# One block for constants and plan, run lengths by a multiplying scan, and the first sixteen gathers issued from the plan

## The chip, the cores and the metric

The kernel runs on one core of a Trainium2 chip. The metric is the time of one execution on the device in microseconds; less is better. The kernel before took 4607.9 us in the median of three runs (4600.47 to 4623.24).

A core has five engines, each with its own queue of instructions: PE (TensorE, matmuls and transposes), DVE (VectorE), ACT (ScalarE), POOL (GpSimd) and SP (SyncE, which here only issues DMAs). They wait for one another by semaphores.

## What is computed

A graph of 100000 nodes with 128 features each and 50000 edges, sorted by destination, goes through four layers with a residual each:

```python
edge_index = jnp.stack([src, dst])
h = relu(layernorm(x)); x = x + L0(h)   # two mean convolutions, each with W_conv, W_lin and two biases
h = relu(layernorm(x)); x = x + L1(h)   # filters from edge_attr_20 and edge_weight, summed by dst, two dense layers
h = relu(layernorm(x)); x = x + L2(h)   # edge_weight * h[src], summed by dst, then W and b
h = relu(layernorm(x)); x = x + L3(h)   # degree-normalised sum over edges and self loops
```

The part that matters here is the first convolution of L0: for every node the mean of h[src] over its incoming edges, times W_conv0, plus h times W_lin0. A mean needs, for each edge, one over the number of edges with the same destination.

## The kernel before

The edges are cut into blocks of 128 (390 full blocks and a rest), the nodes into tiles of 128; a round handles two edge blocks (B = 2) and four node tiles (T = 4), and there are 196 rounds (STEPS). Before any round runs, the kernel lays constants and a plan in SBUF.

`build` (from L2089) runs a list of passes, each inside `one_pass`, which ends with a block in which POOL clears the pass's semaphores; every engine meets at that barrier. In order: `load_constants`, `plan_pass`, `clear_tables` (does nothing on the path taken), `first_pass`, `second_pass` and the later layers. Two paths are compiled, "sorted" and "general"; the plan writes two flags to `paths`, and each pass reads them when it starts. The sorted path is the one taken.

`load_constants` (L125). SP loads nine weight matrices, nine biases spread over all partitions, and five small things (23 DMAs, L158 to L165). POOL makes the identity, a triangle, zeros and an index column. PE waits for all loads, then transposes each matrix into the same PSUM bank, one at a time, and DVE copies each out before the next (L189, L197). DVE then adds bias pairs and splits five biases into three bf16 parts each, in a chain of nine operations on three partitions (L209 to L217).

`plan_pass` (L1055). POOL fills seven tiles, among them the key rows' margins, then SP loads 18 pieces: the destinations of each block as a row with 128 neighbours before and after it (`key_rows`, three times 128 columns for four groups of blocks), sources twice and edge weights. DVE converts them and compares tile starts with block starts; PE counts these into `ps_c`. DVE then finds run lengths: with H = 384 columns it marks where a key differs from its neighbour, multiplies the mark by the column number, and carries the largest on with a scan of (max, max), once forwards and once backwards; the inverse of the sum is `share`. Only after `share` is done does DVE copy out the transposed columns `key_col`, `src_col`, `weight_col`, `add_col`, `share_col` (L1158), for which PE transposes rows in turn through two PSUM banks. After that come b0 and last from the counts (L1165), three tests for the path (L1168 to L1175), `at_block` (L1179, eight comparisons), the slots (L1183 to L1186), two products on PE that give `place` (L1218, L1190), and the flags (L1192 to L1196). A `Chain` (`link`) makes DVE wait for its own last operation after nearly each.

`first_pass` (L1304) is a software pipeline. `Rounds.run` writes its stages with a lag each: in round r a stage handles item r minus its lag. POOL gathers the source rows of both blocks of item e from x by indirect DMA into one of eight slots of `stage` (L1368), two rounds ahead, and from item 8 on waits until the relu of item e - 8 has freed the slot; it also adds halves of the statistics (L1377, L1378). DVE measures rows (bn_stats, L1393 for edges, L1398 for nodes, whose items come eight rounds behind the edges), computes variance, inverse and offset, makes the selection matrix (L1295) and copies results out (L1440). ACT applies root, relu and two PSUM copies (L1457, L1465, L1468, L1478, L1482, L1487). PE transposes, multiplies by W_conv0 and sums each node tile (L1502, L1505, L1513, L1525, L1527). SP loads node rows (L1277), stores results and clears another table (L1351); the first eight loads and the clears are behind no wait of their own.

In this pass POOL's order is written out straight, and its gather is:

```python
def gather(e, s):
    if known(e, 8):
        pool.wait_ge(s_relu, e - 7)
    for q in range(B):
        pool.indirect_dma_start(out=stage[:, s, q, :], ...src_col[:, e * B + q:e * B + q + 1]...).then_inc(s_got[s], 16)
...
rounds.run_straight(((-2, gather, STEPS), (1, add_halves, NORMS)))
```

Of the kernel before, what the change touches and what calls it, by code (L numbers as in the profile page):

```python
# [10 lines left out]
P = 128  # L11
N, D = 100000, 128
E, R = 50000, 20
W = D + 4
# [108 lines left out]


def load_constants(k, a):  # L125


    nc = k.nc
    mats = ["L0_gnn_W_conv0", "L0_gnn_W_lin0", "L0_gnn_W_conv1", "L0_gnn_W_lin1", "L1_gnn_W_in2f",
            "L1_gnn_W_f2", "L1_gnn_W_o1", "L1_gnn_W_o2", "L2_gnn_W"]  # L130
    rows = ["L0_gnn_b_conv0", "L0_gnn_b_lin0", "L0_gnn_b_conv1", "L0_gnn_b_lin1", "L1_gnn_b_in2f",
            "L1_gnn_b_f2", "L1_gnn_b_o1", "L1_gnn_b_o2", "L2_gnn_b"]
    k.ident, k.tri = k.sb("ident", [P, P]), k.sb("tri", [P, P])
    k.spare_i, k.spare = k.sb("spare_i", [P, 1], I32), k.sb("spare", [P, 1])
    k.eps, k.turn = k.sb("eps", [P, 1]), k.sb("turn", [P, 1])
    k.zeros = k.sb("zeros", [P, J, W])
    k.wt, k.bias = k.sb("wt", [P, len(mats), P]), k.sb("bias", [P, len(rows) + 2, D])
    k.f1, k.f1_t = k.sb("f1", [P, R]), k.sb("f1_t", [R, P])
    k.f1_bias = k.sb("f1_bias", [P, 1])
    k.o1_bias = k.sb("o1_bias", [P, 1])  # L140
    k.ones3, k.bias3 = k.sb("ones3", [3, P], BF16), k.sb("bias3", [3, 5, D], BF16)
    k.conv_bias, parts = k.sb("conv_bias", [P, 1]), k.own("conv_bias_parts", [P, 2])
    k.raw = k.own("raw", [P, len(mats), P])
    part, rest3 = k.own("part", [3, 3, 5, D], BF16), k.own("rest3", [3, 2, 5, D])
    s_third = k.sem("s_third")
    s_const, s_load, s_pe, s_sum = k.sem("s_const"), k.sem("s_load"), k.sem("s_pe"), k.sem("s_sum")
    psw = k.ps_a
    k.B3 = {m: k.bias3[:, n, :] for n, m in enumerate(rows[4:9])}
    k.W = {m: k.wt[:, n, :] for n, m in enumerate(mats)}
    k.B = {m: k.bias[:, n, :] for n, m in enumerate(rows)}  # L150
    k.B["L0_0"], k.B["L0_1"] = k.bias[:, len(rows), :], k.bias[:, len(rows) + 1, :]
    n_mats = len(mats)

    with nc.Block() as block:
        @block.sync
        def _(sp):
            for n, m in enumerate(mats):
                sp.dma_start(k.raw[:, n, :], a[m]).then_inc(s_load, 16)  # L158
# [2010 lines left out]
```

## Time and profile before

| what | value |
|---|---|
| median of three runs | 4607.9 us |
| lowest, highest | 4600.47, 4623.24 us |
| the profiled execution | 4599.42 us |
| its span | 4597.7 us, 128506 instructions |
| mean granted clock of PE | 0.947 |
| PE busy | 4061.1 us (88%) |
| DVE busy | 3657.5 us (80%) |
| ACT busy | 3192.4 us (69%) |
| POOL busy | 3174.0 us (69%) |
| HBM read, written | 550.85 MB, 351.47 MB |

The times of rows are microseconds from the start of the span unless marked ns. A timeline row gives the start, the time from start to end, the engine, the line of the kernel, the operation, output and inputs, how many instructions are merged in the row, and in brackets the idle time of the engine just before it with what ended it. SPq marks a DMA being issued by SP, not its transfer. "issue" means that nothing the profile shows was waited for. The granted clock is a share of 2.4 GHz, so 0.50 is the lower level of 1.2 GHz.

### The profile page before, as it was taken

To read this page: it belongs to the slowest core of one execution; us is meant where nothing else is said; L and a number is where in the kernel's file an instruction comes from. 1 tells how busy PE (TensorE), PEld (TensorE's weight loads), DVE (VectorE), ACT (ScalarE), POOL (GpSimd) and SP (SyncE) were. 2 spreads that over 40 slices of the span, in tenths; PEclk is the share of its full clock that TensorE was granted. 3 is DMA by queue.
4 is the path that set the end of the run, shared out by engine and by line. 5 is a ranking of instruction groups with operands and counts; after the bars stand their busy time and mean duration, and the time that the engine had idled before them with its cause. 6 is when DMAs were issued, how large, how long until landed. Compare 5 with 4: busy or idle time off the path is not lost. (4 is left out here: it accounts for less than half of the span.)

```text
span 4597.7 us, 128506 instructions
## 1 busy us (share of the span) xinstructions
PE 4061.1 (88%) x29274; PEld 3468.3 (75%) x29275; DVE 3657.5 (80%) x12393; ACT 3192.4 (69%) x9458; POOL 3174.0 (69%) x3407
## 2 busy tenths in 40 slices
PE   2799999899999969888888887999779999879998
PEld 1799999899999967666666665666557777758887
DVE  5799999656666547777777777999879999958887
ACT  0799999644343327666666657999757777678886
POOL 0777777377777746888888874444488888477774
PEclk8799999999999988999989988999989999989999
DMA  1677777689999865556665559999958888879997
GB/s 42 187 247 244 246 244 245 185 236 273 267 270 266 259 182 92 92 92 93 93 92 92 93 79 235 300 300 299 249 119 207 206 206 206 194 194 251 251 247 195
DMA packets 1528950, 904.42 MB, mean 197 GB/s; under 512 B 142413, under 2 KB 1472368, under 8 KB 1528792
## 3 DMA queue, kind: packets, MB, share of 16 engines
q1 hardware_dynamic: 1409623, 745.99, 58.4%
q0 software_dynamic: 119168, 156.70, 20.0%
q8 instruction: 53, 0.87, 0.1%
q14 instruction: 106, 0.86, 0.1%
HBM read 550.85 MB, written 351.47 MB: 196 GB/s over the span
## 5 line engine op out<-in xcount | busy, mean ns | idle before, releaser
L1295 DVE TENSOR_TENSOR select<-lane,place 128x1024 f32<-128x1024 f32 x784 | 954.4, 1218 | 19.7 <-PEq L118 15.0
L635 POOL DMA_INDIRECT sums<-summed,sidx x392 | 645.3, 1646 | 126.5 <-issue 118.5
L1368 POOL DMA_INDIRECT stage<-x,src_col x392 | 442.6, 1129 | 279.7 <-ACT h L1468 140.3
L1801 POOL DMA_INDIRECT stage<-table,src_col x392 | 476.1, 1215 | 100.4 <-issue 100.3
L1638 POOL DMA_INDIRECT stage<-table,src_col x392 | 393.5, 1004 | 152.8 <-issue 147.3
L2021 POOL DMA_INDIRECT stage<-table,src_col x392 | 404.7, 1032 | 131.1 <-issue 129.0
L1527 PE MATMUL ps_c<-ring,select 128*128 x3136 | 479.4, 275 | 0.0
L1736 PE MATMUL ps_c<-ring,select 128*128 x3136 | 478.3, 275 | 0.0
L944 POOL TENSOR_TENSOR x<-x,bias 128x512 f32<-128x512 f32 x196 | 255.3, 1303 | 289.8 <-POOLq L58 289.8
L2085 PEld LDWEIGHTS ps_c<-ring,select 128*128 128x128 f32 x3136 | 382.2, 192 | 94.3 <-issue 94.3
L1692 ACT ACTIVATE ring<-ps_sum,share_col 128x128 f32 (+1 forms) x392 | 122.5, 364 | 432.1 <-PE ps_sum L1722 425.5
L1527 PEld LDWEIGHTS ps_c<-ring,select 128*128 128x128 f32 x3136 | 414.4, 192 | 0.0
L1736 PEld LDWEIGHTS ps_c<-ring,select 128*128 128x128 f32 x3136 | 413.2, 192 | 0.0
L1974 PE MATMUL ps_c<-ring,select 128*128 x3136 | 404.5, 282 | 0.9 <-DVE select L1295 0.9
L1974 PEld LDWEIGHTS ps_c<-ring,select 128*128 128x128 f32 x3136 | 367.1, 192 | 45.6 <-issue 45.6
L2085 PE MATMUL ps_c<-ring,select 128*128 x3136 | 382.8, 275 | 0.0
L1667 DVE TENSOR_TENSOR y<-ps_c,res 128x512 f32<-128x512 f32 x196 | 135.6, 692 | 304.3 <-PE ps_c L1736 303.6
L763 ACT ACTIVATE h<-rows,shift,rstd 128x128 f32<-128x128 f32 x392 | 171.8, 485 | 258.1 <-DVE shift L666 258.1
L2063 ACT ACTIVATE h<-node_x 128x128 f32<-128x128 f32 x784 | 319.9, 479 | 2.8 <-PE ps_c L2085 2.8
L1468 ACT ACTIVATE h<-node_x,shift,rstd 128x128 f32<-128x128 f32 x784 | 320.5, 481 | 0.0
L1734 PE MATMUL ps_c<-wt,h_t 128*128 128x128 f32 x1568 | 307.1, 278 | 7.4 <-ACT ring L1692 3.5
L2041 DVE SCALAR_TENSOR_TENSOR y<-ps_c,node_x 128x128 f32<-128x128 f32 x784 | 220.8, 345 | 113.3 <-PE ps_c L2085 106.8
(256 smaller groups left out, 11685.1 us busy)
## 6 DMA issues: line engine op xcount, KB each, us to landing
table<-y SPq DMA_DIRECT2D x390, 264.0 KB
node_x<-table SPq DMA_DIRECT2D x390, 264.0 KB, 4.0
table<-y SPq DMA_DIRECT2D x390, 256.0 KB, 3.2
sums<-zeros SPq DMA_DIRECT2D x195, 264.0 KB
agg<-sums SPq DMA_DIRECT2D x195, 264.0 KB
node_x<-x SPq DMA_DIRECT2D x195, 256.0 KB, 3.0
node_x<-table SPq DMA_DIRECT2D x195, 256.0 KB
res<-x SPq DMA_DIRECT2D x195, 256.0 KB
```

The source lines that it names most:

```text
L635: pool.indirect_dma_start(out=sums, out_offset=bass.IndirectOffsetOnAxis(ap=sidx[:, s, q:q + 1], axis=0), in_=summed[:, s, q, :], in_offse ...
L1295: return v.tensor_tensor(select[:, slot, :, :], k.lane[:, :].unsqueeze(1).to_broadcast([P, T * B, P]), k.place[:, bass.ds(i * T * B, T * B ...
L1368: pool.indirect_dma_start(out=stage[:, s, q, :], out_offset=None, in_=table, in_offset=bass.IndirectOffsetOnAxis(ap=k.src_col[:, e * B + q ...
L1468: made = sc.activation(h[:, s % 2, j, :], x[:, (s - A) % 8, j, :], ACT.Relu, bias=shift[:, s, B + j:B + j + 1], scale=rstd[:, s, B + j:B + ...
L1527: last = t.matmul(where[:, j, :], select[:, s % 4, j * B + q, :], ring[:, bass.ds(places[j * B + q], D)], start=False, stop=(q == B - 1))
L1638: pool.indirect_dma_start(out=stage[:, s, q, :], out_offset=None, in_=table, in_offset=bass.IndirectOffsetOnAxis(ap=k.src_col[:, e * B + q ...
L1736: last = t.matmul(where[:, j, :], select[:, s % 4, j * B + q, :], ring[:, bass.ds(places[j * B + q], D)], start=False, stop=(q == B - 1))
L1801: pool.indirect_dma_start(out=stage[:, s, q, :], out_offset=None, in_=table, in_offset=bass.IndirectOffsetOnAxis(ap=k.src_col[:, e * B + q ...
L1974: last = t.matmul(where[:, j, :], select[:, s % 4, j * B + q, :], ring[:, bass.ds(places[j * B + q], D)], start=False, stop=(q == B - 1 an ...
L2021: pool.indirect_dma_start(out=stage[:, s, q, :], out_offset=None, in_=table, in_offset=bass.IndirectOffsetOnAxis(ap=k.src_col[:, e * B + q ...
L2063: made = sc.activation(h[:, s % 4, j, :], x[:, s, j, 0:D], ACT.Relu, bias=x[:, s, j, AUX + 2:AUX + 3], scale=x[:, s, j, AUX + 1:AUX + 2])
L2085: last = t.matmul(where[:, j, :], select[:, s % 4, j * B + q, :], ring[:, bass.ds(places[j * B + q], D)], start=False, stop=(q == B - 1 an ...
```

## The change

The passes `load_constants` and `plan_pass` become one, `prepare`; what lasts is allocated by `constants` ahead of it.

- Order of loads: POOL first fills the key rows' margins; SP loads the key rows behind that alone, with a semaphore of their own, then sources (both uses), weights, and last the 23 constants. DVE fills two of the tiles that POOL filled.
- Order of DVE: counts, b0, `src_col`, `key_col`, `at_block`, `last`, run lengths, tests, slots, `place`, the other columns, the last three operations on the biases, flags. `link` is dropped at a few places.
- Run lengths: one comparison of neighbours (1 where equal), then scans with (multiply, add) over 255 columns on each side: the state becomes state * like + 1, which counts the run up to and from each edge. The column numbers `at`, two comparisons and two products go.
- Constants: PE transposes four matrices into one bank at a time and ACT copies them out in three steps (four instructions). POOL adds bias pairs and makes the three parts of the split; DVE does the last three operations on them.
- Gathers: as soon as `src_col` is there, POOL issues the gathers of items 0 to 7 (16 indirect DMAs) in `prepare`, into `stage`, which is now allocated outside of the first pass. `first_pass` starts with item 8. At the end of its part POOL waits for those gathers.
- PE transposes weights, sources and share after the products for `place` and the constants, partly into `ps_c`.

The diff, cut to its core:

```diff
@@ build
-        with k.one_pass():
-            load_constants(k, a)
-        with k.one_pass():
-            plan_pass(k, a)
-        with k.one_pass():
-            clear_tables(k, sums)
-
-        with k.one_pass():
-            first_pass(k, a, "t0", x, tables[0], sums[2])
+        constants(k)
+        got0 = [k.lasting_sem(f"t0_got{s}") for s in range(8)]
+        with nc.sbuf_tensor("stage0", [P, 8, B, D], FP32) as stage0:
+            with k.one_pass():
+                prepare(k, a, stage0, got0)
+            with k.one_pass():
+                clear_tables(k, sums)
+
+            with k.one_pass():
+                first_pass(k, a, "t0", x, tables[0], sums[2], stage0, got0)
@@ prepare, SP
+            sp.wait_ge(s_around, 2)
+            rows_of(around[:, :, here], dst, s_key_in)
...
+            sp.wait_ge(s_set, 3)
+            rows_of(srow, a["src"], s_src_in)
+            rows_of(arow, a["src"], s_add_in)
+            rows_of(wrow, a["edge_weight"], s_weight_in)
+            for n, m in enumerate(mats):
+                sp.dma_start(raw[:, n, :], a[m]).then_inc(s_const_in, 16)
...
@@ prepare, POOL
+            pool.memset(around[:, :, P:H], BIG).then_inc(s_around, 1)
+            pool.memset(around[:, :, 0:P], -1).then_inc(s_around, 1)
...
+            pool.wait_ge(s_column, 1)
+            for e in range(EARLY):
+                for q in range(B):
+                    pool.indirect_dma_start(out=stage[:, e, q, :], out_offset=None, in_=a["x"],
+                                            in_offset=bass.IndirectOffsetOnAxis(ap=k.src_col[:, e * B + q:e * B + q + 1], axis=0)).then_inc(s_got[e], 16)
+            pool.wait_ge(s_const_in, 16 * n_loads)
+            whole = k.bias[0:3, 4:9, :]
+            p.tensor_copy(part3[:, 0, :, :], whole).then_inc(s_third, 1)
+            p.tensor_tensor(k.conv_bias[:, :], parts[:, 0:1], parts[:, 1:2], ALU.add).then_inc(s_bias, 1)
...
+            pool.wait_ge(s_third, 4)
+            p.tensor_copy(part3[:, 2, :, :], rest3[:, 1, :, :]).then_inc(s_third, 1)
+            for e in range(EARLY):
+                pool.wait_ge(s_got[e], 16 * B)
@@ prepare, DVE
+            link(v.tensor_tensor(like[:, :, 1:H], around_f[:, :, 1:H], around_f[:, :, 0:H - 1], ALU.is_equal))
+
+            dve.wait_ge(s_counted, 1)
+            link(v.tensor_scalar(b0[:, :], psc[:, 0:TILES], -1.0, 0.0, ALU.add, ALU.max))
+            dve.wait_ge(s_turned, 1)
+            v.tensor_copy(k.src_col[:, :], psb[:, 0:C * P]).then_inc(s_column, 1)
+            dve.wait_ge(s_turned, 2)
+            v.tensor_copy(key_col[:, :], psa[:, 0:C * P]).then_inc(s_column, 1)
...
+            for c in range(C):
+                v.tensor_tensor_scan(upto[:, c, 1:2 * P], like[:, c, 1:2 * P], once[:, 1:2 * P], 1.0, ALU.mult, ALU.add)
+                link(v.tensor_tensor_scan(onward[:, c, 2 * P - 2::-1], like[:, c, H - 1:P:-1], once[:, 1:2 * P], 1.0, ALU.mult, ALU.add))
+            link(v.tensor_tensor(share[:, :, :], upto[:, :, P:2 * P], onward[:, :, 0:P], ALU.add))
+            link(v.tensor_scalar(share[:, :, :], share[:, :, :], -1.0, None, ALU.add))
+            v.reciprocal(share[:, :, :], share[:, :, :]).then_inc(s_share, 1)
...
-            link(v.memset(edge[:, :, 0:1], 0.0))
-            link(v.tensor_tensor(edge[:, :, 1:H], around_f[:, :, 1:H], around_f[:, :, 0:H - 1], ALU.not_equal))
-            link(v.tensor_tensor(edge[:, :, :], edge[:, :, :], at[:, :, :], ALU.mult))
-            for c in range(C):
-                link(v.tensor_tensor_scan(begin[:, c, :], edge[:, c, :], edge[:, c, :], 0.0, ALU.max, ALU.max))
...
+            dve.wait_ge(s_third, 5)
+            link(v.tensor_scalar(rest3[:, 0, :, :], part3[:, 0, :, :], k.ident[0:3, 0:1], None, ALU.mult))
...
+            dve.wait_ge(s_totals, 1)
@@ prepare, ACT
+            for n in range(2):
+                act.wait_ge(s_mats, n + 1)
+                sc.activation(k.wt[:, 4 * n:4 * n + 4, :].rearrange("p m n -> p (m n)"), k.ps_sum[:, 1, :], ACT.Copy).then_inc(s_kept, 1)
...
@@ first_pass, POOL
             def gather(e, s):
-                if known(e, 8):
-                    pool.wait_ge(s_relu, e - 7)
+                if e < EARLY:
+                    return
+                pool.wait_ge(s_relu, e - 7)
```

## Rows read from the trace of the kernel before

**Rows 1.** Busy time by stretch: stretch, length, engines (instructions), clock, DMA share, GB/s.

```profile
140.00:160.00 20.00, 13.41 (x52) 10.39 (x51) 15.21 (x87) 16.18 (x48) 16.61 (x29) 0.50 0.39 113
...
200.00:300.00 100.00, 100.00 (x902) 100.00 (x901) 95.77 (x370) 95.71 (x266) 69.74 (x105) 1.00 0.79 245
```

**Rows 2.** Timeline, end of the constants and start of the plan.

```profile
27.33 0.87 DVE L217 SCALAR_TENSOR_TENSOR bias<-part,ident,rest 3x640 bf16<-3x640 bf16 x1
29.28 0.95 POOL L1103 MEMSET key_rows<- 128x1024 int32 x1 [26.50 <-POOLq L118]
```

**Rows 3.** Timeline, the plan's first and last load issue and DVE's start.

```profile
32.46 0.38 SPq L1088 DMA_DIRECT2D key_rows<-dst  x1
...
39.77 0.25 SPq L1098 DMA_DIRECT2D key_rows<-dst  x1
43.29 0.96 DVE L1130 CAST around_f<-key_rows 128x1536 f32<-128x1536 int32 x1 [4.59 <-DMA key_rows<-dst]
```

**Rows 4.** Timeline of DVE in the plan.

```profile
48.69 1.75 DVE L1142 TENSOR_TENSOR edge<-around_f 128x1532 f32<-128x1532 f32 x1
...
52.27 3.94 DVE L1145 TENSOR_TENSOR_SCAN begin<-edge 128x384 f32<-128x384 f32 x4
...
66.10 3.35 DVE L1154 RECIPROCAL share<-share 128x512 f32<-128x512 f32 x1
...
69.91 0.67 DVE L1158 CAST src_col<-ps_b 128x512 int32<-128x512 f32 x1
...
76.49 0.97 DVE L1168 TENSOR_TENSOR last<-last,b 128x784 f32<-128x784 f32 x1
...
83.33 4.39 DVE L1179 TENSOR_SCALAR at_block<-b,part 128x784 f32<-128x784 f32 x8
...
94.84 0.97 DVE L1190 TENSOR_TENSOR place<-ps_a,tile_no 128x784 f32<-128x784 f32 x1 [2.43 <-PE ps_a L1218]
...
101.86 0.14 DVE L1196 CAST paths<-total 1x1 int32<-1x1 f32 x1
```

**Rows 5.** Timeline of PE in the plan: the counts, the first product for place.

```profile
46.67 2.78 PE L1206 MATMUL ps_c<-starts_after,ones_h 128*128 128x512 bf16 x8 [25.12 <-DVE starts_after L1133]
...
87.78 6.95 PE L1218 MATMUL ps_a<-at_block,around_f 128*128 128x512 f32 x16 [14.71 <-DVE at_block L1179]
```

**Rows 6.** Timeline of the first pass's start, by engine, until the first node relu.

```profile
106.12 1.28 ACT L1457 ACT_TABLE_LOAD   x1 [106.12 <-PEq L118]
...
110.25 1.15 POOL L1368 DMA_INDIRECT stage<-x,src_col  x1 [75.42 <-issue]
...
111.70 0.94 POOL L1368 DMA_INDIRECT stage<-x,src_col  x1 [0.30 <-issue]
...
117.77 0.49 DVE L1393 BATCH_NORM_STATS2 stats<-stage 128x6 f32<-128x128 f32 x2 [11.19 <-DMA stage<-x,src_col]
...
126.60 0.88 ACT L1465 ACTIVATE plain<-stage,shift,rstd 128x128 f32<-128x128 f32 x2 [2.79 <-DVE shift L1429]
...
134.32 0.17 DVE L1414 TENSOR_TENSOR var<-square,inner 128x6 f32<-128x6 f32 x1 [1.62 <-POOL both L1378]
...
137.92 0.85 DVE L1398 BATCH_NORM_STATS2 stats<-node_x 128x6 f32<-128x128 f32 x4
...
149.41 1.63 ACT L1468 ACTIVATE h<-node_x,shift,rstd 128x128 f32<-128x128 f32 x4
```

**Rows 7.** Timeline, starts of the second pass and of the last pass.

```profile
901.07 1.28 ACT L1682 ACT_TABLE_LOAD   x1 [11.09 <-PEq L118]
...
901.77 1.49 POOL L1638 DMA_INDIRECT stage<-table,src_col  x1 [33.53 <-issue]
...
4027.78 3.50 DVE L1295 TENSOR_TENSOR select<-lane,place 128x1024 f32<-128x1024 f32 x3 [9.18 <-PEq L118]
...
4030.15 1.95 POOL L2021 DMA_INDIRECT stage<-table,src_col  x1 [0.30 <-issue]
```

**Rows 8.** One line's instructions: ns min/median/max, first to last start; form.

```profile
L944 POOL TENSOR_TENSOR x<-x,bias x196: 1265/1277/1771, 2783.6 to 3309.1; 128x512 f32<-128x512 f32 x196
```

More of the change, by code:

```diff
@@ L1049 @@
 BIG = 1 << 20
-def plan_pass(k, a):
-    nc = k.nc
-    s_load, s_set, s_rows, s_tp, s_col = (k.sem(f"plan_{x}") for x in ("load", "set", "rows", "tp", "col"))
-    s_link, s_first, s_before, s_place, s_flags = (k.sem(f"plan_{x}") for x in ("link", "first", "before", "place", "flags"))
+EARLY = 8
+MATS = ["L0_gnn_W_conv0", "L0_gnn_W_lin0", "L0_gnn_W_conv1", "L0_gnn_W_lin1", "L1_gnn_W_in2f",
+        "L1_gnn_W_f2", "L1_gnn_W_o1", "L1_gnn_W_o2", "L2_gnn_W"]
+ROWS = ["L0_gnn_b_conv0", "L0_gnn_b_lin0", "L0_gnn_b_conv1", "L0_gnn_b_lin1", "L1_gnn_b_in2f",
+        "L1_gnn_b_f2", "L1_gnn_b_o1", "L1_gnn_b_o2", "L2_gnn_b"]
@@ new lines, in prepare @@
+def prepare(k, a, stage, s_got):
+    nc = k.nc
+    mats, rows = MATS, ROWS
+    n_mats, n_loads = len(mats), len(mats) + len(rows) + 5
+    s_around, s_ident, s_iota, s_set = (k.sem(f"plan_{x}") for x in ("around", "ident", "iota", "set"))
+    s_key_in, s_src_in, s_weight_in, s_add_in, s_const_in = (k.sem(f"plan_{x}_in") for x in ("key", "src", "weight", "add", "const"))
+    s_float, s_starts, s_counted, s_read, s_turned, s_column = (k.sem(f"plan_{x}") for x in ("float", "starts", "counted", "read", "turned", "column"))
+    s_flags, s_place, s_placed, s_share, s_mats, s_kept = (k.sem(f"plan_{x}") for x in ("flags", "place", "placed", "share", "mats", "kept"))
+    s_link, s_bias, s_third, s_total, s_totals = (k.sem(f"plan_{x}") for x in ("link", "bias", "third", "total", "totals"))
@@ new lines, in _ @@
+            v.tensor_copy(k.src_col[:, :], psb[:, 0:C * P]).then_inc(s_column, 1)
+            dve.wait_ge(s_turned, 2)
+            v.tensor_copy(key_col[:, :], psa[:, 0:C * P]).then_inc(s_column, 1)
+            for c in range(C):
+                for q in range(B):
+                    made = v.tensor_scalar(at_block[:, c, q, :], b0[:, :], part[:, c:c + 1], float(-q), ALU.subtract, ALU.is_equal)
+            made.then_inc(s_flags, 1)
+            v.tensor_scalar(last[:, :], psc[:, 1:TILES + 1], -1.0, 0.0, ALU.add, ALU.max).then_inc(s_read, 1)
@@ L1152, in _ @@
-            link(v.tensor_tensor(share[:, :, :], begin[:, :, here], finish[:, :, here], ALU.add))
-            link(v.tensor_scalar(share[:, :, :], share[:, :, :], -1.0, float(H), ALU.mult, ALU.add))
-            v.reciprocal(share[:, :, :], share[:, :, :]).then_inc(s_col, 1)
-            for n, tile in enumerate((key_col, k.src_col, k.weight_col, k.add_col, k.share_col)):
-                dve.wait_ge(s_tp, n + 1)
-                v.tensor_copy(tile[:, :], (psa, psb)[n % 2][:, 0:C * P]).then_inc(s_col, 1)
```

280 lines of the change are left out of this document (128 added, 152 removed).

## Prediction

> **What bounds the kernel now.** I read first the busy time by stretch, then the front of the kernel in order of time, then the start of the first pass engine by engine. By stretch the kernel is a row of passes with a barrier between them. In the first pass from 200 us on, PE is busy in every one of 100 us at full clock [rows 1]: 902 matmuls, 34 to a round of four node tiles, so 26.5 rounds or 3.77 us each. Nothing there is touched. Ahead of it stands a front of 106 us: constants until 28.2, the plan until 102.0, passage to the first pass until 106.1, and then a ramp, in which the first pass waits for its gathers and PE is mostly idle at a clock of 0.50 [rows 1, 2, 4, 6]. The edit lies wholly in this front. Since every pass starts behind a barrier, a microsecond taken from the front reaches the end, and none of it can be hidden by a later pass.
>
> In the front, the reader is to see who runs alone. DVE's plan is one chain: from 43.29 to 102.0 it stands still only for PE (2.4 us before the first place [rows 4], longer before the second, and a few tenths). So the new block is costed as DVE's new chain, plus whatever another engine lets it wait for.
>
> **The change, part by part (times of the new kernel count from its start).**
>
> Loads. Constants and plan were in series: 28.2 us of constants and 1.1 of passage [rows 2]. Now POOL fills only the keys' margins first. The first of the two fills takes 0.95 us [rows 2], the second has half its columns, and POOL's first own instruction starts at 0.8, so SP starts the nine key loads at 2.2. SP needed 1.2 us for three (32.46 to 33.66) and 2.9 for the other six, so they are issued at 6.3; the last was issued at 40.02 and landed for DVE at 43.29, 3.3 us later [rows 3]. Taken: key rows at 9.4 (8.4 if the emptier queue lands in 2.3 us). The index tiles and two fills that DVE takes over (about 4 us) lie under that.
>
> DVE until the gathers can start. The conversion 1.0, the four comparisons 2.2 (half of at_block's eight): 12.6. PE counts in 2.8 us [rows 5], ready at 15.5; DVE meanwhile does two casts (0.7) and the comparison of neighbours, 1.75 as the old one [rows 4], until 15.1, so it waits 0.5. Then b0 1.0 and src_col 0.6: **17.3, the gathers may go**. Turning the two row tiles costs PE 1.4 beside b0.
>
> DVE after that. key_col 0.6, at_block 4.3 (83.33 to 87.64), last 1.0: 23.2. The run lengths: before, two edge comparisons, two products, a conversion and eight scans of 384 columns took 48.59 to 64.91, 16.3 us. Now eight scans of 255. A scan of 384 took 0.96 us; against the tensor_tensor's 1.76 for 1536 columns, a fixed part of about 0.15 is in it, so 2.1 ns a column and 0.69 for 255 [rows 4]: 8 scans with their links 5.7 us, at 28.9. The scan multiplies and adds where the old took two maxima; no row shows that pair. Lower bound 5.0, upper 7.7 (no gain by the shorter row); I take the same rate. share, its subtraction and the reciprocal, 0.7 + 0.5 + 3.3: 33.4. late with its sum 1.5, the three tests 6.8 (76.49 to 83.33): 41.7. Slots 4.7 (from at_block's end at 87.7 to 92.4, where the idle time before place begins): 46.4. The two place products no longer wait: PE starts them at 22.2 and needs 6.95 for the first and no more for the second [rows 5], done by 36.1; 2.0: 48.4. Three copies like src_col's 2.1, two small ones 0.6: **51.1**. The last three operations on the biases 2.3 (0.87 for each of the longer two [rows 2]) and the totals 0.9 (101.11 to 102.0): **54.3** if nothing else is late. PE's constant transposes leave DVE: about 7 us of PE and ACT after 36.1, and the share turn follows place at 47.5; 1.1 us, before DVE wants it at 49.8. Nothing.
>
> POOL, which is new beside this chain. It issues 16 gathers, then splits the biases in a chain of five operations with three sums, for which DVE waits at 51.1. An undisturbed gather costs 0.94 + 0.30 of issue [rows 6], so 20.0 for 16. The first gather of the program began 4.1 us after ACT entered the pass, that of the second pass 0.7 after it [rows 6, 7]; so some 3.5 us seem to be paid on first use, and are paid here at 17.3. Beside DVE's comparisons of the last pass a gather took 1.95 [rows 7]; DVE is dense here, and I put down 4 us for it (0 to 16). The split: POOL needs 1.3 us for a two-input operation of 512 columns [rows 8], so 1.6 for 640, twice; the three casts between 0.6 (rate of its fills) and 1.6; sums and waits 1.4: 6.6 to 9.4, taken 8. POOL is done at 17.3 + 3.5 + 20 + 4 + 8 = 52.8, that is **1.7 us late**: end of the block 56.0.
>
> Passage. Before 4.1 us (102.0 to 106.1) with 11 semaphores cleared. Now 27; clearing four cost, with everything else at that barrier, 1.1 in all [rows 2], so 16 more cost 0 to 1.6, taken 1.0. First pass entered at **61.1 instead of 106.1: 45.0 us gained** (39 to 49).
>
> Ramp. Before, the first edge rows are measured 11.7 us after entry, and then a round takes 2.75 us: the relu of round 0 begins at 126.60 and ACT's node part of round 8 at 149.41, 0.8 of it round 8's own edge part. POOL sets it by two gathers and two small sums a round, and DVE waits for it [rows 6]. Round 8, the first with node rows, is measured 31.4 after entry. Now eight rounds of rows lie there at entry. DVE's own work in such a round is about 1.15 us (2.75 less 1.62 of waiting [rows 6]), so the relu of round 0, which needs four rounds, begins near entry + 5.4 and frees slot 0 at 6.3. POOL issues gather 8 (2.2 us), and it lands as the first did, 5.1 us after its last issue ended (112.6 to 117.8), with SP's ungated loads and clears in the same queues: measured at entry + 13.7. **17.7 gained.** If POOL's 4.1 us of delay belongs to entering the pass and not to a first gather, it stays: 14. Upper end 19. Behind round 8 the limits are those of before: POOL's 2.75 until ACT's first node relu [rows 6], then ACT's and PE's rounds. That part gives and takes nothing.
>
> Sum: 45.0 + 17.7 = 62.7. The profiled execution took 4599.4 us (span 4597.7 and 1.7 around it): 4536.7. The median of the three runs is 4607.9, 8.5 above it: 4545.2. I name the middle, **4541**.
>
> **Rivals.** First, POOL becomes the last of the block. For: the gathers now lie wholly beside a dense DVE, and the last pass shows 1.95. If all sixteen take 1.95 + 0.30, they need 36 instead of 24 us, DVE gets the split at 65 and the block ends at 68: 12 us less gained, 50.7, or 4553 by the same middle. Against: in the first pass, beside a DVE busy 96% of the time, POOL fits its work into every 3.77 us and still waits. The Trainium skill speaks here against the change (SBUF — State Buffer, section on the two separate sides): while VectorE runs an operation in a two-port mode, GpSimd can't write the descriptors of its DMAs. By its rule at_block's 4.3 us would be a stretch without gathers, and the block would end some 4 us later. The stretched gather of [rows 7] agrees with it in direction only.
>
> Second, the ramp gives nothing, since the gather of round 8 is behind loads and clears, or DVE's short rounds are bound by something that the paced ramp hides. Then 45.0 remain: 4559. For: DMA is saturated just after entry. Against: the first gathers landed in the same crowd in 5.1 us. On the delay of the first gather, the skill (GPSIMD Engine Reference, Instruction dispatch) states that the first call to a freshly loaded kernel pays a load of some 6 us unseen in the profile; the delay seen is 4.1. By it, the delay would move into the block.
>
> Third, the block isn't the dense chain that I made of it: with seven hand-overs between DVE, PE and POOL, and 41 loads on one queue, more than 40 us would have to be lost for no measurable change. No row suggests it.
>
> Fourth, slower: the clock. PE's round of 3.77 us holds at full clock; at 0.50 [rows 1] it would last about twice as long. PE rose from 0.50 only after it had become dense at the ramp's end. If the shorter ramp left it at the lower level, each round would cost some 3.6 us more, and after 24 rounds (63 + 23 us to make up) the kernel is slower than before by over 0.5%. Against: the run of work ahead of the rise is the same from round 8 on.
>
> **How the numbers follow.** Forecast 0.67, POOL last 0.15, no ramp gain 0.12, a broken chain 0.04, slower 0.02. A measurement of this kernel can tell about 0.5% (23 us) from no change. The first three are faster by more than that: 0.94; same 0.04; slower 0.02. The range: the largest gain that my bounds make (49 + 19 from 4599) is 4531, less a few us of spread between runs, and the smallest of the likely cases is 39 + 14 from 4608, 4555, with the second rival at 4559 and spread on top: 4524 to 4566.
>
> **What would show it.** The first gather at 17 to 21 us; a 255-column scan at 0.69 us; DVE's wait before the bias thirds (1.7 forecast, 0 to 14 possible), and what ended it; entry at 61; the first stats right after entry, the first node stats 14 after it; from there to the second pass the same distance as before. Wrong would make me: a scan of over 0.95, a first gather past 25, a wait inside the block that isn't POOL's split, or a first-pass round other than 3.77 us.

## The result, and the profile after

The changed kernel took 4523.05 us in the median of five runs (4521.56 to 4534.04) against 4607.9 for the kernel before: a ratio of 0.9822, 95% interval 0.98 to 0.9843. The forecast was 4541 with a range of 4524 to 4566, whose lower end the median misses by 1 us. Two later series of the same kernel gave 4548.96 and 4534.81, so its three medians are 26 us apart, while those of the kernel before are 2.3 apart (4605.97 to 4608.27). I therefore judge the forecast by stretches of the trace that the edit touches. Front and first pass together repeat to 0.3 us in three executions of the kernel after (837.4 to 837.7) and to 1.7 in two of the kernel before (901.1 and 902.8). I come back to the 26 us at the end.

| profiled execution | before | after |
|---|---|---|
| its time, its span | 4599.42, 4597.7 us | 4522.98, 4521.3 us |
| end of DVE's plan | 102.0 | 57.44 |
| first pass entered (ACT's table load) | 106.1 | 63.0 |
| first node relu on ACT | 149.4 | 86.1 |
| first pass, from entry to entry of the second | 795.0 | 774.4 |
| PE busy, granted clock | 88%, 0.947 | 90%, 0.949 |

Timeline of DVE in the new block of the kernel after: start, time, engine, line, operation, and in brackets the idle time before it. It answers to [rows 3, 4].

```profile
10.06 0.96 DVE L1120 CAST around_f<-key_rows 128x1536 f32<-128x1536 int32 x1 [2.54 <-DMA key_rows<-dst]
...
16.33 0.97 DVE L1132 TENSOR_SCALAR b<-ps_c 128x784 f32<-128x784 f32 x1 [0.70 <-PE ps_c L1215]
17.34 0.69 DVE L1134 CAST src_col<-ps_b 128x512 int32<-128x512 f32 x1
...
18.54 5.05 DVE L1139 TENSOR_SCALAR at_block<-b,part_no 128x784 f32<-128x784 f32 x8
...
24.99 0.66 DVE L1147 TENSOR_TENSOR_SCAN onward<-like,once 128x255 f32<-128x255 f32 x1
...
30.78 3.35 DVE L1150 RECIPROCAL share<-share 128x512 f32<-128x512 f32 x1
...
39.10 1.54 DVE L1160 TENSOR_SCALAR bad<-last 128x784 f32<-128x784 f32 x1
...
49.82 0.97 DVE L1174 TENSOR_TENSOR place<-ps_a,tile_no 128x784 f32<-128x784 f32 x1
...
54.15 0.54 DVE L1186 TENSOR_SCALAR rest<-part,ident 3x640 f32<-3x640 bf16 x1
...
57.30 0.14 DVE L1196 CAST paths<-total 1x1 int32<-1x1 f32 x1
63.30 0.18 DVE L1477 MEMSET stats<- 128x144 f32 x1 [5.86 <-issue]
```

The block is the dense chain that was forecast: from 10.06 to its end DVE waits once, 0.70 us for the counts. The scan that multiplies and adds costs 0.66 to 0.69 us for 255 columns, the 0.69 that the forecast had from the scan with two maxima in [rows 4]. Neither `place` nor the thirds of the biases (54.15) wait for anybody.

Timeline of POOL in the same block: the first two gathers, the last, and the split. It answers to the gathers of [rows 6].

```profile
18.32 1.14 POOL L1082 DMA_INDIRECT stage<-x,src_col  x1 [11.83 <-DVE src_col L1134]
19.77 0.94 POOL L1082 DMA_INDIRECT stage<-x,src_col  x1 [0.30 <-issue]
...
37.65 0.94 POOL L1082 DMA_INDIRECT stage<-x,src_col  x1 [0.30 <-issue]
38.58 1.05 POOL L1086 CAST part<-bias 3x640 bf16<-3x640 f32 x1
...
40.92 1.39 POOL L1091 TENSOR_TENSOR rest<-bias,part 3x640 f32<-3x640 f32 x1
...
44.83 0.94 POOL L1097 CAST part<-rest 3x640 bf16<-3x640 f32 x1
```

The first gather starts 0.3 us after `src_col` ends, the sixteenth ends at 38.6, the split at 45.8. DVE wants the split at 54.15, so POOL is 8.4 us early, not 1.7 us late.

Timeline of the first pass's start in the kernel after, all engines, answering to [rows 6]:

```profile
62.87 1.49 SPq L1312 DMA_DIRECT2D node_x<-x  x3
63.04 1.28 ACT L1492 ACT_TABLE_LOAD   x1 [23.75 <-PEq L118]
...
63.51 0.49 DVE L1428 BATCH_NORM_STATS2 stats<-stage 128x6 f32<-128x128 f32 x2
...
67.20 0.88 ACT L1500 ACTIVATE plain<-stage,shift,rstd 128x128 f32<-128x128 f32 x2 [0.91 <-DVE shift L1464]
68.35 0.97 POOL L1403 DMA_INDIRECT stage<-x,src_col  x1 [0.31 <-ACT plain L1500]
...
75.39 0.49 DVE L1428 BATCH_NORM_STATS2 stats<-stage 128x6 f32<-128x128 f32 x2 [1.14 <-DMA stage<-x,src_col]
75.79 0.85 DVE L1433 BATCH_NORM_STATS2 stats<-node_x 128x6 f32<-128x128 f32 x4
...
86.08 1.63 ACT L1503 ACTIVATE h<-node_x,shift,rstd 128x128 f32<-128x128 f32 x4
```

DVE measures rows the moment the pass begins, since eight rounds lie in `stage`. Round 8 is measured 12.4 us after entry (75.39 less 63.04), where the forecast said 13.7 and the kernel before needed 31.4. The busy time by stretch shows the rest of the pass untouched [rows 1]; the columns are PE, PEld, DVE, ACT, POOL, then clock, DMA share and GB/s:

```profile
80.00:100.00 20.00, 14.55 (x67) 12.30 (x67) 16.04 (x84) 16.36 (x49) 16.30 (x30) 0.54 0.44 128
100.00:120.00 20.00, 20.00 (x182) 20.00 (x182) 17.73 (x75) 19.21 (x54) 12.31 (x21) 1.00 0.75 229
...
200.00:300.00 100.00, 100.00 (x901) 100.00 (x901) 97.05 (x371) 95.86 (x266) 71.06 (x108) 1.00 0.79 246
```

The clock rises from 0.50 to 1.00, that is to 2.4 GHz, between 98 and 99 us, when PE had been dense since 95, and 901 matmuls in the 100 us from 200 on are the old 3.77 us a round.

**The length of each pass**, read from the start of ACT's table load in each, is the measure for all that follows. Front is everything ahead of the first pass.

| kernel (span, us) | front | first | second | filter, edges | filter, nodes | linear | last |
|---|---|---|---|---|---|---|---|
| before (4597.7) | 106.1 | 795.0 | 816.4 | 1058.0 | 552.2 | 699.9 | 570.1 |
| before, again (4608.1) | 107.5 | 795.3 | 826.7 | 1059.1 | 554.0 | 699.9 | 565.6 |
| after (4521.3) | 63.0 | 774.4 | 819.1 | 1044.7 | 548.8 | 699.8 | 571.5 |
| after, again (4557.0) | 63.7 | 774.0 | 823.3 | 1054.4 | 568.7 | 699.7 | 573.2 |
| after, third (4535.5) | 63.6 | 773.8 | 819.2 | 1053.1 | 558.6 | 699.8 | 567.4 |
| gathers undone (4568.9) | 63.6 | 791.8 | 822.0 | 1060.7 | 558.0 | 699.3 | 573.5 |
| old scan (4544.8) | 74.0 | 774.2 | 823.6 | 1055.8 | 551.5 | 699.7 | 566.0 |
| gathers alone (4594.0) | 110.3 | 774.9 | 828.3 | 1059.9 | 554.4 | 699.7 | 566.5 |
| split on DVE (4545.9) | 64.4 | 773.8 | 830.0 | 1057.1 | 552.9 | 699.7 | 568.0 |
| runs first (4558.1) | 63.6 | 774.7 | 836.5 | 1051.4 | 559.8 | 699.7 | 572.4 |
| split amid gathers (4549.5) | 62.7 | 775.0 | 826.4 | 1056.8 | 554.4 | 699.2 | 575.0 |
| 16 more semaphores (4526.4) | 63.9 | 773.6 | 823.5 | 1046.8 | 549.8 | 699.3 | 569.5 |
| split amid, none cleared (4539.2) | 60.4 | 774.3 | 827.5 | 1057.8 | 552.7 | 700.0 | 566.5 |

Front and first pass together, the only places that the edit touches, are 63.7 us shorter in the first pair; the forecast had 62.7. The first pair differs by 76.4, and the other 12.7 lie in passes whose code is the same.

The 43.1 us of the front split by rows. DVE's chain starts with the key conversion, at 10.06 in place of 43.29: 33.2 us from joining the two passes and loading the keys first. From there the chain takes 47.4 us in place of 58.7: 11.3 us. The passage is 1.5 us longer. The 47.4 repeat well: 47.38, 47.40 and 47.39 us in the three executions, so differences of a few tenths in this length can be read.

### The profile page after: what moved, and what is told of

The parts are those of the page before. It is cut to its first block and busy times, and to the rows that moved or that the text cites. A ratio compares the mean times of both kernels' runs of the same rounds, so it can differ in the third digit from the quotient of the medians.

```text
span 4521.3 us, 128491 instructions
## 1 busy us (share of the span) xinstructions
PE 4052.4 (90%) x29274; PEld 3465.3 (77%) x29275; DVE 3640.2 (81%) x12371; ACT 3193.8 (71%) x9463; POOL 3171.5 (70%) x3412
## 3 DMA queue, kind: packets, MB, share of 16 engines
q0 software_dynamic: 119168, 156.70, 20.1%
## 5 line engine op out<-in xcount | busy, mean ns | idle before, releaser
L1330 DVE TENSOR_TENSOR select<-lane,place 128x1024 f32<-128x1024 f32 x784 | 954.0, 1217 | 18.9 <-PEq L118 14.4
L540 POOL DMA_INDIRECT sums<-summed,sidx x392 | 631.8, 1612 | 127.4 <-issue 119.1
L1403 POOL DMA_INDIRECT stage<-x,src_col x376 | 429.5, 1142 | 197.9 <-ACT h L1503 137.8
```

What stands on the lines that cost most here:

```text
L540: pool.indirect_dma_start(out=sums, out_offset=bass.IndirectOffsetOnAxis(ap=sidx[:, s, q:q + 1], axis=0), in_=summed[:, s, q, :], in_offse ...
L1330: return v.tensor_tensor(select[:, slot, :, :], k.lane[:, :].unsqueeze(1).to_broadcast([P, T * B, P]), k.place[:, bass.ds(i * T * B, T * B ...
L1403: pool.indirect_dma_start(out=stage[:, s, q, :], out_offset=None, in_=table, in_offset=bass.IndirectOffsetOnAxis(ap=k.src_col[:, e * B + q ...
```

## The experiments

My theory, A: the gain is a sum of two parts that don't touch each other, a front of 43 us (order of loads, merged block, shorter scans) and a ramp of 20 us (the gathers), DVE is last in the block, and what else the totals show is scatter of later passes. The rivals were that POOL or the clock has a share in it, and that the surplus belongs to the change.

**Both kernels again.** No edit.

> The kernel before, unchanged, for the length of each pass from one profile to the next. Theory A (the change is worth what it does before round 8 of the first pass, some 64 us; the other 12.7 us of the two first profiles are scatter of the filter pass): the ratio to the kernel before is 1.00, and the filter pass, 1058 us from ACT's table load to the next in the first profile, can come out anywhere in 1040 to 1060. Theory B (a later pass really runs faster under the change, by its place in memory or its instructions): the filter pass is 1058 again, within 2 us.

Measured 4607.18 us, ratio 0.9998 (0.9987 to 1.001). The pass over the filter's edges took 1059.1 us, which fits both theories, so this run alone decides nothing. It shows what the front scatters by without any edit: 107.5 us for 106.1.

> The changed kernel, unchanged. Theory A: front and first pass as in its first profile (entry at 63, first pass 774), the filter pass anywhere in 1040 to 1060, and 64 us (ratio about 0.986) as the mean gain over many runs. Theory B: the filter pass is 1045 again, within 2 us, and the gain stays at 76 us or more.

Measured 4548.96 us (4533.73 to 4558.76), ratio 0.9861 (0.9838 to 0.9883). Front and first pass are again 63 to 65 us shorter (837.7 against 901.1 and 902.8), while this kernel's later passes are 35 us longer than in its first execution. The edges took 1054.4 us, not the 1045 of theory B, and the gain of the median is 59 us, not 76 or more: theory B falls. What moved the total between the two executions lies outside of the stretches that the edit touches. A third series asked how wide that is:

> The kernel after once more. Both theories: block end, passage and ramp as before (key rows start to block end 47.4 us, passage 5.6, round 8 measured at entry + 12.4). Theory A (the surplus of the first pair is scatter of the untouched passes): front and first pass together again 63 to 65 us shorter than in the kernel before, median anywhere from 4523 to 4550. A rival (the first median was the odd one and belongs to one session): the median is within 4 us of 4548.

Measured 4534.81 us (4523.15 to 4538.54), ratio 0.9839 (0.9814 to 0.9864); front and first pass 837.4, so 63.7 to 65.4 shorter. The median lies between the other two, 13.2 from the 4548 of the rival, which falls.

**The gathers undone, the rest kept.**

```diff
-            for e in range(EARLY):
-                for q in range(B):
-                    pool.indirect_dma_start(out=stage[:, e, q, :], ...
...
-            for e in range(EARLY):
-                pool.wait_ge(s_got[e], 16 * B)
@@ first_pass
-                if e < EARLY:
-                    return
-                pool.wait_ge(s_relu, e - 7)
+                if known(e, 8):
+                    pool.wait_ge(s_relu, e - 7)
```

> The changed kernel without the sixteen gathers in the block; the first pass issues them itself, as before. My theory: the block ends as in the changed kernel (DVE's chain sets it, 57.4), or 1 us sooner where the gathers lengthened DVE's comparisons; the first pass is longer by the ramp's share, 19 us (774 to 793), with the first gather again some 4 us behind ACT's entry; the total lies 18 to 20 us above the changed kernel. Rival (the ramp's gain is given back by later waits of POOL and ACT): the total lies under 8 us above it.

Measured 4567.34 us, ratio 0.991 (0.9895 to 0.9925), 18.4 above the kernel after in the same session. That this meets the 18 to 20 of the expectation proves little, since medians of one kernel lie up to 26 us apart; the evidence is the stages. The front stays at 63.6, the first pass is 17.4 to 18.0 longer (791.8 against 773.8 to 774.4): that much of the ramp's gain is the gathers'. Against the kernel before, that first pass is still 3.2 us shorter, and POOL shows why. Timeline of POOL and DVE in this kernel:

```profile
19.16 4.38 DVE L1133 TENSOR_SCALAR at_block<-b,part_no 128x784 f32<-128x784 f32 x8
...
26.76 1.81 DVE L1141 TENSOR_TENSOR_SCAN onward<-like,once 128x255 f32<-128x255 f32 x1
...
39.88 0.57 DVE L1151 TENSOR_SCALAR bad<-last 128x784 f32<-128x784 f32 x1
...
64.44 1.14 POOL L1396 DMA_INDIRECT stage<-x,src_col  x1 [32.58 <-issue]
```

The first gather of this program starts 0.8 us after the entry of the pass, where the kernel before needed 4.1 [rows 6] and the expectation had some 4 again. So the 4.1 us belong neither to a first gather nor to entering this pass. `at_block` without gathers beside it takes 4.38 and not 5.05 us. The split now runs from 23.85 to 31.9 beside the scans, and those of them that it meets take up to 1.81 us in place of 0.66.

**The gathers alone, in the old plan.** They follow `src_col` in `plan_pass`; nothing else is changed.

```diff
+            pool.wait_ge(s_col, 6)
+            for e in range(EARLY):
+                for q in range(B):
+                    pool.indirect_dma_start(out=stage[:, e, q, :], ...
+            for e in range(EARLY):
+                pool.wait_ge(s_got[e], 16 * B)
```

> The kernel before, with nothing changed but the sixteen gathers: POOL issues them in the plan once src_col is there, and waits for them; stage is allocated outside. Theory A (the ramp's gain stands by itself, whatever the front is): the plan ends within 1 us of 102, the first pass is 775 to 778 instead of 795, the total lies 17 to 21 us under the kernel before (ratio 0.9955 to 0.9963). Rival (the early gathers are worth something only with the other parts, or are given back in the first pass): under 8 us.

Measured 4593.47 us, ratio 0.9965 (0.9952 to 0.9978), 14.8 below the kernel before. The first pass is 20.1 us shorter (774.9), all of the ramp's gain. The front is 4.2 us longer than in the first execution of the kernel before and 2.8 longer than in the second, and the plan ends at 105.8, not within 1 us of 102. DVE's first and a long operation, then PE's first product for `place` in this kernel and in the second execution of the kernel before:

```profile
45.23 0.96 DVE L1140 CAST around_f<-key_rows 128x1536 f32<-128x1536 int32 x1 [6.09 <-DMA key_rows<-dst]
...
85.52 4.87 DVE L1189 TENSOR_SCALAR at_block<-b,part 128x784 f32<-128x784 f32 x8
```

```profile
90.44 8.06 PE L1228 MATMUL ps_a<-at_block,around_f 128*128 128x512 f32 x16 [15.44 <-DVE at_block L1189]
```

```profile
88.33 7.75 PE L1218 MATMUL ps_a<-at_block,around_f 128*128 128x512 f32 x16 [14.72 <-DVE at_block L1179]
```

Most of the excess is not the gathers' doing. The key rows landed 1.9 us later than in the first execution (45.23 against 43.29) and 1.4 later than in the second, long before the first gather at 72.81. The product took 8.06 us against 6.95 and 7.75; the granted clock during it was 0.68, 0.79 and 0.71, so two executions of the kernel before, neither with early gathers, already differ by 0.8 us here. What lies beside the gathers is `at_block`, 4.87 against 4.39, and one test, 0.82 against 0.57; the passage is 0.4 longer. That is 1.1 us. The rest of what the median's gain of 14.8 lacks to the 17 to 21 expected is of the size by which the stages vary without an edit. The two parts add up: a front 42.5 us shorter with the gathers undone (63.6 for 106.1) and a first pass 20.1 shorter with the gathers alone, 62.6 together, against 63.7 with both.

**The old run lengths in the new block.**

```diff
-            link(v.tensor_tensor(like[:, :, 1:H], ..., ALU.is_equal))
...
+            link(v.tensor_tensor(edge[:, :, 1:H], ..., ALU.not_equal))
+            link(v.tensor_tensor(edge[:, :, :], edge[:, :, :], at[:, :, :], ALU.mult))
+                link(v.tensor_tensor_scan(begin[:, c, :], edge[:, c, :], edge[:, c, :], 0.0, ALU.max, ALU.max))
...
```

The column numbers come back too; they are made ahead of the key conversion.

> The changed kernel with the old run lengths (column numbers, two comparisons, two products, scans of 384 columns with two maxima). My theory: DVE's chain sets the block, so it ends 11 us later (16.3 us of old operations against 5.2 of new scans; the single comparison of the new way lay under the wait for the counts), and the total is 11 us above the changed kernel. Rival (POOL, with its gathers and the split of the biases, is as late as DVE's chain): less than 5 us, since DVE would only fill a wait.

The block ends at 68.39, and counted from the start of the key conversion it takes 58.2 against 47.4 us: 10.8 more where 11 were forecast. The first pass keeps its 774.2. So nearly all of the 11.3 us by which the new chain is shorter than the old one are the scans and what goes with them. With the old run lengths the new chain, at 58.2, is as long as the old one (58.7): the waits for PE that the new order avoids are made up for by the bias operations that it takes in and by what POOL costs it. The total, 4546.59 (ratio 0.9869, 0.9851 to 0.9887), doesn't show the 11 us: it is 2.4 below the kernel after of the same session, and they are lost in the scatter of the later passes. POOL beside it is worth a look:

```profile
23.55 0.95 POOL L1083 DMA_INDIRECT stage<-x,src_col  x1 [0.30 <-issue]
24.80 2.34 POOL L1083 DMA_INDIRECT stage<-x,src_col  x1 [0.30 <-issue]
...
29.25 1.61 POOL L1083 DMA_INDIRECT stage<-x,src_col  x1 [0.30 <-issue]
...
32.41 2.78 POOL L1083 DMA_INDIRECT stage<-x,src_col  x1 [0.30 <-issue]
35.49 2.18 POOL L1083 DMA_INDIRECT stage<-x,src_col  x1 [0.30 <-issue]
```

and DVE in the same stretch:

```profile
24.57 1.75 DVE L1146 TENSOR_TENSOR edge<-around_f 128x1532 f32<-128x1532 f32 x1
26.36 1.76 DVE L1147 TENSOR_TENSOR edge<-edge,at 128x1536 f32<-128x1536 f32 x1
28.16 4.00 DVE L1149 TENSOR_TENSOR_SCAN begin<-edge 128x384 f32<-128x384 f32 x4
...
32.32 1.75 DVE L1151 TENSOR_TENSOR edge<-around_f 128x1532 f32<-128x1532 f32 x1
...
35.10 1.76 DVE L1153 TENSOR_TENSOR edge<-edge,at 128x1536 f32<-128x1536 f32 x1
```

The longest gathers, 2.18 to 2.78 us, lie over one or two of the long operations with two inputs, which themselves keep their time; beside scans of 384 columns a gather takes up to 1.62. The 1.95 of [rows 7], beside `select` operations with two inputs, is of this kind. The new run lengths removed these operations from the gathers' stretch.

**The split back on DVE.** Its eight operations, as before in `load_constants`, stand ahead of the thirds.

```diff
@@ prepare, POOL
-            p.tensor_copy(part3[:, 0, :, :], whole).then_inc(s_third, 1)
...
@@ prepare, DVE
-            dve.wait_ge(s_third, 5)
+            dve.wait_ge(s_const_in, 16 * n_loads)
+            link(v.tensor_copy(part3[:, 0, :, :], whole))
...
```

> The changed kernel, with the whole split of the biases on DVE again, five operations and three sums of about 3.9 us. Theory A (POOL's split slows DVE's tests and slots beside it: four of them took 1.54, 1.05, 1.54 and 0.96 instead of 0.57): those go back to 0.57, which gives 2.8 back, and the block ends about 1 us later than 57.4. Theory B (these stretches have another cause, the gathers say): they stay, and the block ends at 61.3.

Measured 4547.04 us, ratio 0.9869 (0.9839 to 0.9898). From the key conversion the block takes 48.2 us, 0.8 more than the kernel after. DVE pays 3.7 us for the split and gets most of it back, for its tests and slots are undisturbed:

```profile
39.57 0.57 DVE L1146 TENSOR_SCALAR bad<-last 128x784 f32<-128x784 f32 x1
...
52.27 0.47 DVE L1176 CAST part<-bias 3x640 bf16<-3x640 f32 x1
52.78 0.81 DVE L1177 TENSOR_TENSOR rest<-bias,part 3x640 f32<-3x640 f32 x1
```

The operation that took 1.54 us at 39.10 in the kernel after takes 0.57, and tests and slots together 11.5 us (35.94 to 47.46) in place of 14.4. So the 2.9 us by which the tests and slots overran are the price of POOL's split beside them: moving the split to POOL saved 0.8 us, not 3.7.

**Run lengths ahead of `src_col`**, so that the gathers start later and the slack of POOL is used up.

```diff
+            for c in range(C):
+                v.tensor_tensor_scan(upto[:, c, 1:2 * P], ...
+            v.reciprocal(share[:, :, :], share[:, :, :]).then_inc(s_share, 1)
             dve.wait_ge(s_counted, 1)
```

> The changed kernel with the run lengths (scans to reciprocal) ahead of b0 and src_col, so that the gathers start 9.5 us later. It asks how much slack POOL has beside DVE's chain. From the changed kernel's profile: gathers from 27.9 to 48.2, split to 55.4 or 56, while DVE wants it at 54.1: a wait of 1 to 2 us before the thirds and the block that much later (58.5 to 59.5). The rival of my prediction (gathers beside a dense DVE stretch to 1.95 us each): the split comes past 65, the block past 68.

Measured 4554.22 us, ratio 0.9875 (0.9851 to 0.9899). Here the wait does appear; DVE, with POOL's last operation ahead of it:

```profile
54.73 0.54 DVE L1186 TENSOR_SCALAR rest<-part,ident 3x640 f32<-3x640 bf16 x1 [2.12 <-POOL part L1097]
```

```profile
53.92 0.71 POOL L1097 CAST part<-rest 3x640 bf16<-3x640 f32 x1
```

The gathers start at 27.67, 9.35 us later, and the split is ready at 54.6, 8.9 later. That eats the 8.4 us of slack and leaves a wait. Another of 0.8 us, for PE, comes ahead of `weight_col`. The block takes only 0.2 us more and ends at 58.0, not at the 58.5 to 59.5 expected, as the tests and slots lie beside gathers now, which hardly disturb them (0.57 to 0.81). POOL as the last engine is a real mechanism, only its point is some 8 us away from where this kernel stands.

**The split between the tenth and the eleventh gather**, so that it lies beside the reciprocal.

```diff
-            for e in range(EARLY):
+            for e in range(0, 5):
...
             p.tensor_copy(part3[:, 2, :, :], rest3[:, 1, :, :]).then_inc(s_third, 1)
+            for e in range(5, 8):
+                for q in range(B):
+                    pool.indirect_dma_start(out=stage[:, e, q, :], ...
```

> The changed kernel with POOL's split after ten of the sixteen gathers, beside DVE's reciprocal and single-input reductions instead of its tests. If POOL's two-input operations and casts hinder only some of DVE's operations, fewer of them lie beside it: the four stretched ones go back to 0.57 (2.8 us), one or two others stretch by up to 1 us, the block ends 1 to 2.5 us sooner than 57.4. If every operation of DVE is hindered alike: no change of over 0.5 us.

Measured 4547.4 us, ratio 0.9861 (0.9837 to 0.9885). From the key conversion the block takes 46.4, 1.0 less. The reciprocal isn't disturbed, but what follows it meets the split's end:

```profile
31.43 3.35 DVE L1154 RECIPROCAL share<-share 128x512 f32<-128x512 f32 x1
...
36.11 2.12 DVE L1160 TENSOR_TENSOR last<-last,b 128x784 f32<-128x784 f32 x1
38.27 0.96 DVE L1161 TENSOR_SCALAR bad<-last 128x784 f32<-128x784 f32 x1
```

**The passage.** Sixteen unused semaphores more, and, in another kernel with the last order, none of the plan's cleared:

```diff
+    for x in range(16):
+        k.sem(f"plan_more{x}")
```

```diff
-    s_link, s_bias, s_third, s_total, s_totals = (k.sem(...
+    s_link, s_bias, s_third, s_total, s_totals = (k.lasting_sem(...
```

> Sixteen semaphores more in the block of the plan, used by nothing and cleared at its end. If clearing is what lengthened the passage (4.1 us before with 11 cleared, 5.6 after with 26): again 16 x 0.1 = 1.6 us more, passage 7.2. If something else in the merged block did it (the wait of POOL, the longer code): passage stays at 5.6.

> The order of the run in which POOL makes the parts between the tenth and the eleventh gather, and the semaphores of the plan are kept to the end and not cleared behind it. If clearing costs 0.1 us each: passage 5.6 - 2.6 = 3.0, entry at 60, 3.7 us before the kernel after (1.0 of it from the order of POOL). If clearing costs nothing: entry at 62.7. In the median neither can be told from 4548, since the later passes scatter by more.

The kernel with sixteen more was run once (4528.12 us), so only its trace counts. DVE's idle time from the end of the plan to the first pass, in the kernel with more and in that with none:

```profile
64.17 0.18 DVE L1479 MEMSET stats<- 128x144 f32 x1 [6.88 <-issue]
```

```profile
60.64 0.18 DVE L1481 MEMSET stats<- 128x144 f32 x1 [4.26 <-issue]
```

With 0, 26 and 42 semaphores of the plan cleared it is 4.26, 5.86 and 6.88 us: 0.062 and 0.064 us each, so the 1.0 us taken for sixteen was right, and the 0.1 each of the expectation too much. The order of POOL doesn't matter here: with the split amid the gathers and 26 cleared it is 5.86 too. The kernel before shows 4.39 with ten, where this line gives 4.9, and with the gathers alone in the old plan, also ten, it is 4.77; so some half a microsecond of the passage has another cause, which stays open. The kernel with none cleared enters the first pass at 60.4 (60 forecast), 2.6 us earlier than the kernel after, the best front of all; its total, 4538.04 (ratio 0.9851, 0.9825 to 0.9878), can't be told from 4534.81 of the same session.

## Why the prediction was right

Step by step, measured in the kernel after:

- **Key rows** 9.4 forecast, 10.06 measured (9.93 to 10.71 in all executions with the new block). SP had issued the last of them at 6.85, 0.55 later than taken, and it landed 3.2 us after that.
- **`src_col` and the gathers' start** 17.3, measured 18.0 and 18.3: the counts wait was 0.70 (0.5 forecast).
- **Scans** 5.7 us for eight, measured 5.2 from 24.39 to 29.59. The bound of 0.95 a scan wasn't needed.
- **DVE's chain alone** 54.3, measured 57.44. The key rows explain 0.7 of it; besides, the step "DVE after that" was under-sized by two terms: `at_block` 5.05 where [rows 4] has 4.39, and tests and slots 14.4 us (35.43 to 49.82) where the same operations take 11.5 with POOL idle, in the kernel with the gathers undone (38.87 to 50.39). Both are what POOL's work costs DVE. I had asked only what DVE costs POOL.
- **POOL** 52.8, measured 45.8. The first-use delay of 3.5 us came out as nothing, the 4 us for contention as 0.4 (sixteen gathers from 18.32 to 38.58 take 20.3 where undisturbed ones would take 19.9), the split as 7.2 for 8. The forecast wait of 1.7 us before the thirds didn't occur: the prediction had POOL as the last engine of the block, and it was DVE. That the block still ended near its forecast, 57.4 for 56.0, is luck, since POOL's missing wait and DVE's longer chain nearly cancel.
- **Passage** 5.1, measured 5.6. The price of a semaphore was about right, though the old constants' pass clears five, not the four that the prediction counted. **Entry** 61.1, measured 63.0: 43.1 us gained for 45.0.
- **Ramp** 17.7 (14 to 19), measured 20.6 in the first pair, above my upper end of 19. Gather 8 was issued 5.3 us after entry for the 6.3 taken and landed 4.8 after its last issue for 5.1; round 8 stood 19.0 us earlier, the first node relu 20.3.
- **Sum** 62.7, measured 63.7 in the first pair, and 63.4 to 65.4 for the next two executions against either of the kernel before. Here too errors cancel: 1.9 us too much for the front, 2.9 too little for the ramp. Front and ramp came about as forecast, but for POOL's place in the block and the delay of the first gather; that the sum is right to 1 us is partly luck.

From 4599.4, the forecast's own sum gives 4536.7, between the medians of 4534.8 and 4549.0. The profiled 4522.98 lies 13.7 below it, above all because the pass over the filter's edges was 13.3 us shorter. In that pass POOL adds rows into a table by indirect DMA, and its line shows the difference; the kernel after, after again, and the kernel before (line, busy us, mean ns, idle time before it):

```profile
L540 POOL DMA_INDIRECT sums<-summed,sidx x392 | 631.8, 1612 | 127.4 <-issue 119.1 <-DMA sums<-summed,sidx 7.0 <-ACT summed L700 1.3
```

```profile
L540 POOL DMA_INDIRECT sums<-summed,sidx x392 | 643.6, 1642 | 127.3 <-issue 118.5 <-DMA sums<-summed,sidx 6.7 <-ACT summed L700 2.2
```

```profile
L635 POOL DMA_INDIRECT sums<-summed,sidx x392 | 645.3, 1646 | 126.5 <-issue 118.5 <-DMA sums<-summed,sidx 6.7 <-ACT summed L795 1.3
```

34 ns in 392 such DMAs are 13.3 us, and the same kernel shows 1612 and 1642, so the size of this term isn't fixed by the code. What makes such a DMA longer in one execution than in another stays open, as does what spreads the second pass (816 to 837 us in thirteen executions of untouched code) and that over the filter's nodes (549 to 569). One pattern I can't rule out: the filter's edges took 1058.0 to 1060.7 in the four executions that lack the new block or its gathers, and 1044.7 to 1057.8 in the nine that have both. The four untouched passes whose lengths vary, taken together, show no such order: 2997 to 3014 us in the four, 2984 to 3020 in the nine. By the medians of one session each, the kernel after is 85, 59 and 71 us shorter, 72 in the mean, where the stretches that the edit touches give 63 to 65. Three series can't tell whether the other 7 to 9 us are chance.

**The rivals.** POOL last (0.15) fell by 8.4 us of slack; it is what the run with the run lengths first turned on. The Trainium skill's rule behind it (SBUF — State Buffer, "Who interferes with whom": a two-port operation of DVE and a GpSimd operation exclude each other, whoever comes second waits) would have stopped the gathers for 4.3 us. The trace doesn't agree: the gathers beside `at_block` take 0.94 and 0.95 us after the first, whose 1.14 [rows 6] shows too. It was `at_block` that got longer, by 0.66 us over four gathers, far less than the 0.94 that each of them lasts. The same section of the Trainium skill says that `tensor_tensor` with two inputs in SBUF collides only with GpSimd operations that read SBUF, and infers that the writing of descriptors is none of these. The gathers of up to 2.78 us beside such operations show that an indirect gather as a whole does collide; it also reads its row numbers from SBUF, and which of the two is hindered no run here shows. No ramp gain (0.12) fell by 20.6 us. That the delay of 4.1 us would move into the block, for which the prediction named the Trainium skill (GPSIMD Engine Reference, "Instruction dispatch": a first call to a freshly loaded kernel pays a load of about 6 us), found no row: the first gather came 0.3 us after `src_col`, and 0.8 after entry with the gathers undone. A broken chain (0.04) fell with the 0.70 us of waiting, the clock (0.02) with the rise ahead of 100 us.

## What to carry to other kernels

Where every stage ends at a barrier, read the front of the kernel as one chain on one engine: a microsecond taken there reaches the end, and its parts add. When work is moved to an idle engine, price what it does to the engine that stays, operation by operation, since here a split worth 3.7 us saved 0.8. And when the total scatters by more than the part in question, judge by the lengths of the stages, which told 1 us from nothing where medians of one kernel stood 26 us apart; but take two executions of the kernel before as well, since its own front differed by 1.4 us.

## What the runs showed of the hardware

- An indirect gather beside `TENSOR_SCALAR` or a scan of 255 columns takes 0.94 to 1.07 us and costs the former 15% (4.38 to 5.05 for eight); beside scans of 384 columns it takes up to 1.62, beside `TENSOR_TENSOR` of 1532 columns with two inputs up to 2.78 us, and costs DVE nothing there (1.75 us each, with it and without). An ordinary two-input or casting operation of POOL stretches DVE's neighbours: 0.57 to 1.54, 0.98 to 2.12, a scan 0.66 to 1.81.
- Clearing a semaphore between passes costs 0.063 us (DVE idle for 4.26, 5.86, 6.88 us with 0, 26, 42 of the plan's cleared).
- The 4.1 us ahead of the first gather in the kernel before are not a price of a first gather. What they are wasn't found. A fetch of instructions fell into them in both executions of that kernel (between 108 and 109 us, and between 109 and 110), and ahead of the entry at 63.6 in the kernel without early gathers (two, between 61 and 63), which is an argument and no proof.
